# Expert 0's first 256 rows read and computed during the last group's dispatch, and scatters in two chains

## What was changed

Scatters: tile m's scatter of the first choice waits only for the one of tile m-1's first choice, and the second likewise, on two counters; the last group's scatters have a counter of their own. Places: with the third group, VectorE adds to expert 0's base for the fourth group what the expert lacks to 256 rows, so that its first 256 slots hold nothing of the fourth group (the largest count takes that in). Expert 0: its first 256 rows and its b2 are read by SyncE when the first 24 scatters have landed; once the flag is known, TensorE turns these two tiles and does both layers over them. Then the other 320 rows, read behind all 32 scatters, are turned and computed. The weights of expert 1 are requested behind the late turns. The buffers of the experts' stage are laid out earlier in the program, at the same addresses. The other experts keep their two halves of 288 columns; expert 1's turns are spread differently over expert 0's second layer. The work at the end of attention (`FILLED_END`) is spread from step 20 of the last pair on instead of step 21.

```diff
+            if g == 2:
+                for m in range(12):
+                    r = e.matmul(bank[:, 32:40], c_ones128b, f_ms[:, m * 8:(m + 1) * 8],
+                                 start=(m == 0), stop=(m == 11))
...
+                if i == 2:
+
+
+                    e.wait_ge(S["gz"], 1)
+                    e.tensor_scalar(out=f_tot[:, 0:1], in0=bank[:, 32:33], scalar1=-1.0,
+                                    scalar2=float(EARLY), op0=ALU.mult,
+                                    op1=ALU.add).then_inc(S["gpx"], 1)
+                    e.wait_ge(S["gpx"], 1)
+                    e.tensor_scalar(out=f_pad[:, 0:1], in0=f_tot[:, 0:1], scalar1=0.0,
+                                    scalar2=None, op0=ALU.max).then_inc(S["gpad"], 1)
                 if i == 3:
-                    e.tensor_reduce(f_cnt[:, 0:1], bank[:, 32:40], axis=AX.X,
-                                    op=ALU.max).then_inc(S["gcn"], 1)
+                    e.wait_ge(S["gio"], 1)
+                    e.tensor_tensor(out=f_tot, in0=bank[:, 32:40], in1=f_pad,
+                                    op=ALU.add).then_inc(S["gtt"], 1)
...
                     weigh_dve(e, i)
-                else:
+                if i == 2:
+                    e.wait_ge(S["gpad"], 1)
+                    emptied(e, 8, "p", 2)
+                    e.tensor_scalar(out=c_iota[:, 8:40:8], in0=c_iota[:, 8:40:8],
+                                    scalar1=f_pad[:, 0:1], scalar2=None,
+                                    op0=ALU.add).then_inc(S["gio"], 1)
...
+            for k in range(2):
+                e.wait_ge(S[f"sc{k}"], 16 * 12)
+            e.wait_ge(S["av"], 1024)
+            e.dma_start(out=f_rows.rearrange("p (j f) -> p j f", f=XW // 2)[:, 0:EARLY // 128, :],
+                        in_=xbuf[0:EARLY, :].rearrange("(j p) f -> p j f", p=128)).then_inc(
+                            S["rowa"], 16)
+            for oh in range(2):
+                e.dma_start(out=f_b2[0][oh],
+                            in_=b2[0:1, oh * 512:(oh + 1) * 512].broadcast_to((128, 512))
+                            ).then_inc(S["b20"], 16)
+
+        def scattered(e):
+            for k in range(2):
+                e.wait_ge(S[f"sc{k}"], 16 * 12)
+            e.wait_ge(S["scl"], 16 * 8)
...
                         if g < 3 and m:
 
-                            e.wait_ge(S["sc"], 16 * (2 * m + k))
+                            e.wait_ge(S[f"sc{k}"], 16 * m)
                         e.indirect_dma_start(
                             out=xbuf[:], out_offset=bass.IndirectOffsetOnAxis(
                                 ap=f_du[k][:, m:m + 1], axis=0),
                             in_=xr_w[:, m * XW // 2:(m + 1) * XW // 2],
-                            in_offset=None).then_inc(S["sc"], 16)
+                            in_offset=None).then_inc(S[f"sc{k}" if g < 3 else "scl"], 16)
...
+            scattered(e)
             for ex in range(NEXP):
                 if ex:
                     e.wait_ge(S["xtr"], NJ * ex)
-                    e.wait_ge(S["wsel"], ex)
-                e.dma_start(out=f_rows.rearrange("p (j f) -> p j f", f=XW // 2)[:, 0:4, :],
-                            in_=xbuf[ex * OWN:ex * OWN + 512, :].rearrange(
-                                "(j p) f -> p j f", p=128)).then_inc(S["rows"], 16)
+                    e.wait_ge(S["wsel"], ex + 1)
+                first = 0 if ex else EARLY
+                e.dma_start(out=f_rows.rearrange("p (j f) -> p j f", f=XW // 2)[
+                    :, first // 128:4, :],
+                    in_=xbuf[ex * OWN + first:ex * OWN + 512, :].rearrange(
+                        "(j p) f -> p j f", p=128)).then_inc(S["rows"], 16)
                 e.dma_start(out=f_rows.rearrange("p (j f) -> p j f", f=XW // 2)[0:part, 4, :],
                             in_=xbuf[ex * OWN + 512:ex * OWN + cap, :]).then_inc(S["rows"], 16)
                 if ex >= 2:
                     e.wait_ge(S["ya"], 2 * NJ * (ex - 1))
-                for oh in range(2):
+                for oh in range(2 if ex else 0):
                     e.dma_start(out=f_b2[ex % 2][oh],
                                 in_=b2[ex:ex + 1, oh * 512:(oh + 1) * 512].broadcast_to(
                                     (128, 512))).then_inc(S[f"b2{ex % 2}"], 16)
...
+        def group(ex, g, cap):
+            first = cap // 2 if ex else EARLY
+            return (first, cap - first) if g else (0, first)
+
         def turn_slots_pe(e, ex, j, cap):
             k = ex * NJ + j
             rows = 128 if j < 4 else cap - 512
-            if j == 0:
+            if k == 0:
+                e.wait_ge(S["rowa"], 16)
+            elif k == EARLY // 128:
+                e.wait_ge(S["rows"], 32)
+            elif j == 0:
                 e.wait_ge(S["rows"], 32 * (ex + 1))
...
+                    if ex == 0 and g == 1:
+                        for j in range(EARLY // 128, NJ):
+                            turn_slots_act(e, 0, j, cap)
+
+
+                        e.wait_ge(S["fu"], UNITS)
+                        scattered(e)
+                        e.dma_start(out=f_w1[1], in_=w1h[1]).then_inc(S["wb1"], 16)
+                        e.dma_start(out=f_w2[1], in_=w2h[1]).then_inc(S["wb2"], 16)
...
         def slots_pe(e, cap):
-            half = cap // 2
+
+            early = EARLY // 128
             emptied(e, 8, "p", 3)
-            for j in range(NJ):
+            for j in range(early):
+                turn_slots_pe(e, 0, j, cap)
+            e.wait_ge(S["wa1"], 16)
+            e.wait_ge(S["xev"], early)
+            first_layer_pe(e, 0, 0, cap)
+            e.wait_ge(S["wa2"], 16)
+            for j in range(early):
+                second_layer_pe(e, 0, j, cap)
+            for j in range(early, NJ):
                 turn_slots_pe(e, 0, j, cap)
             for ex in range(NEXP):
                 wsem = "wb" if ex % 2 else "wa"
                 e.wait_ge(S[wsem + "1"], 16 * (ex // 2 + 1))
                 e.wait_ge(S["xev"], NJ * (ex + 1))
-                for g in range(2):
-                    for hf in range(16):
-                        n = (ex * 2 + g) * 16 + hf
-                        if n >= 4:
-                            e.wait_ge(S["h"], n - 3)
-                        for d in range(8):
-                            r = e.matmul(
-                                pb[n % 4][:, 0:half],
-                                f_w1[ex % 2][:, d * HID + hf * 128:d * HID + (hf + 1) * 128],
-                                f_xT[:, d * cap + g * half:d * cap + (g + 1) * half],
-                                start=(d == 0), stop=(d == 7))
-                        r.then_inc(S["hmm"], 1)
+                for g in range(2) if ex else (1,):
+                    first_layer_pe(e, ex, g, cap)
                 e.wait_ge(S[wsem + "2"], 16 * (ex // 2 + 1))
-                for j in range(NJ):
-
-                    e.wait_ge(S["h"], ex * 32 + (16 if (j + 1) * 128 <= half else 32))
-                    if j == 4 and cap == 576:
-
-                        k = (ex * NJ + j) * 2
-                        e.wait_ge(S["ya"], k - 2)
-                        for hf in range(16):
-                            for oh in range(2):
-                                r = e.matmul(
-                                    pb[4 + (k + oh) % 4][oh * 64:(oh + 1) * 64, :],
-                                    f_hT[:, hf * cap + 512:(hf + 1) * cap],
-                                    f_w2[ex % 2][:, hf * D + oh * 512:hf * D + (oh + 1) * 512],
-                                    start=(hf == 0), stop=(hf == 15))
-                        r.then_inc(S["ymm"], 2)
-                        continue
-                    for oh in range(2):
-                        k = (ex * NJ + j) * 2 + oh
-                        if k >= 4:
-                            e.wait_ge(S["ya"], k - 3)
-                        for hf in range(16):
-                            r = e.matmul(
-                                pb[4 + k % 4],
-                                f_hT[:, hf * cap + j * 128:hf * cap + (j + 1) * 128],
-                                f_w2[ex % 2][:, hf * D + oh * 512:hf * D + (oh + 1) * 512],
-                                start=(hf == 0), stop=(hf == 15))
-                        r.then_inc(S["ymm"], 1)
+                for j in range(0 if ex else early, NJ):
+                    second_layer_pe(e, ex, j, cap)
 
                     if ex + 1 < NEXP:
-                        if j == 1:
-                            e.wait_ge(S["h"], ex * 32 + 32)
-                            turn_slots_pe(e, ex + 1, 0, cap)
-                        elif j in (2, 3):
-                            turn_slots_pe(e, ex + 1, 2 * j - 3, cap)
-                            turn_slots_pe(e, ex + 1, 2 * j - 2, cap)
+                        e.wait_ge(S["h"], ex * 32 + 32)
+                        if ex:
+                            turns = {1: (0,), 2: (1, 2), 3: (3, 4)}.get(j, ())
+                        else:
```

(148 more changed lines are left out.)

## The program it belongs to

```python
x = x + attention(layernorm(x))                    # 16 heads, rotary, x: (4, 4096, 1024)
xt = layernorm(x).reshape(-1, 1024)
w, idx = top_k(xt @ Wg.T + bg, 2);  w = softmax(w, axis=1)
h = relu(einsum("td,ehd->eth", xt, W1) + b1[:, None, :])
y = einsum("eth,eoh->eto", h, W2) + b2[:, None, :]
comb = (one_hot(idx, 8) * w[..., None]).sum(axis=1)
x = x + einsum("eto,te->to", y, comb)
```

## The kernel as it stood

| what | value |
|---|---|
| median of 3 runs (lowest, highest) | 2017.49 us (2013.57, 2021.53) |
| the profiled execution: its time, its span | 2016.01 us, 2014.2 us |
| TensorE matmul busy | 1778.4 us, 88% of the span |
| ScalarE busy | 1363.0 us, 68% |
| VectorE busy | 820.5 us, 41% |
| GpSimd busy | 195.8 us, 10% |
| DMA | 252.94 MB, mean 126 GB/s |
| granted TensorE clock, mean of the core | 0.953 |

### Its profile

How to read it: one execution, slowest core, us unless ns; L and a number is a source line. 1 busy time by engine, 2 the same in 40 slices (tenths; PEclk the granted TensorE clock), 3 DMA queues, 4 the chain that set the end, 5 groups by cost and what they waited for, 6 DMA issues and landing times. The chain is left out here.

```text
span 2014.2 us, 42176 instructions; the slowest of 8 cores (2003.6 to 2014.2 us)
## 1 busy us (share of the span) xinstructions
PE 1778.4 (88%) x14392; PEld 802.0 (40%) x14392; DVE 820.5 (41%) x1653; ACT 1363.0 (68%) x1439; POOL 195.8 (10%) x259
## 2 busy tenths in 40 slices
PE   1869999999999999999999888885159999999997
PEld 1542332333333333333332222222145666556664
DVE  4854544545445445545435425654302111221122
ACT  4669989999999999999999886663032233223330
POOL 0110000010000010000000000011301001110011
PEclk9989989999999999999999998986579999999999
DMA  9535475576566475475495662425367777768533
GB/s 264 148 66 95 80 103 87 92 104 101 91 99 99 82 114 101 77 110 97 72 148 85 137 133 94 132 80 178 126 195 207 199 216 168 201 168 230 147 48 48
DMA packets 87452, 252.94 MB, mean 126 GB/s; under 512 B 26689, under 2 KB 45250, under 8 KB 84546
## 3 DMA queue, kind: packets, MB, share of 16 engines
q0 software_dynamic: 48624, 115.26, 36.5%
q1 hardware_dynamic: 34864, 69.56, 11.3%
q10 hardware_dynamic: 3746, 65.28, 10.0%
HBM read 274.00 MB, written 116.93 MB: 194 GB/s over the span
## 5 line engine op out<-in xcount | busy, mean ns | idle before, releaser
L1165 ACT ACTIVATE arena<-PB,arena 128x1024 bf16<-128x1024 f32 x1024 | 1100.7, 1114 | 133.4 <-PE PB L1039 105.4
L1039 PE MATMUL PB<-arena 64*128 64x512 bf16 x2048 | 405.7, 392 | 40.6 <-ACT arena L1165 38.6
L1056 PE MATMUL PB<-arena 128*64 128x512 bf16 x2048 | 409.4, 407 | 3.3 <-ACT arena L1165 3.3
L1039 PEld LDWEIGHTS PB<-arena 64*128 64x128 bf16 x2048 | 101.8, 93 | 399.5 <-issue 398.4
L1520 PE MATMUL PB<-arena 128*128 128x288 bf16 x2048 | 253.5, 287 | 0.8 <-ACT arena L1469 0.8
L395 PE MATMUL PB<-arena 128*64 128x512 bf16 x1536 | 231.6, 386 | 20.9 <-DVE arena L443 14.2
L1591 DVE TENSOR_TENSOR arena<-arena,PB 128x512 f32<-128x512 f32 (+1 forms) x80 | 54.9, 687 | 432.2 <-PE PB L1548 410.3
L1495 ACT ACTIVATE arena<-PB,arena 128x288 bf16<-128x288 f32 x256 | 128.3, 501 | 145.8 <-PE PB L1520 145.4
L1548 PE MATMUL PB<-arena 128*128 128x512 bf16 x1024 | 224.6, 379 | 0.0
L1520 PEld LDWEIGHTS PB<-arena 128*128 128x128 bf16 x2048 | 200.3, 98 | 54.7 <-issue 3.9
L1056 PEld LDWEIGHTS PB<-arena 128*64 128x64 bf16 x2048 | 109.2, 107 | 226.1 <-issue 226.1
(11 more groups left out here) (132 smaller groups left out, 1165.8 us busy)
## 6 DMA issues: line engine op xcount, KB each, us to landing
w1h<-w1t POOLq DMA_DIRECT2D x64, 512.0 KB, 6.5
w2h<-w2t POOLq DMA_DIRECT2D x64, 512.0 KB, 6.5
arena<-w2h ACTq DMA_DIRECT2D x8, 4096.0 KB, 20.3
arena<-w1h ACTq DMA_DIRECT2D x7, 4096.0 KB, 16.0
arena<-x_roll SPq DMA_DIRECT2D x48, 512.0 KB, 6.7
arena<-arena SPq DMA_DIRECT2D x168, 64.0 KB, 3.4
xbuf<-blank POOLq DMA_DIRECT2D x8, 1290.0 KB, 14.1
arena<-xbuf SPq DMA_DIRECT2D x8, 1032.0 KB, 20.7
```

Source lines behind the costliest of these rows:

```text
L1039: r = e.matmul(pb[(n % 2) * 2 + hp], a_kT[p % 2][hp * 64:(hp + 1) * 64, js * 128:(js + 1) * 128], a_qT[p % 2][hp * 64:(hp + 1) * 64, qc * ...
L1056: r = e.matmul(pb[4][hp * 64:(hp + 1) * 64, :], a_v[p // 2 % 2][:, v0:v0 + 64], a_p[n % NP][:, hp * 512:(hp + 1) * 512], start=(js == 0), ...
L1165: e.activation(out=a_p[n % NP], in_=PB[:, (n % 2) * 1024:(n % 2 + 1) * 1024], func=AF.Exp, bias=s_bias[:, p:p + 1]).then_inc(S["exp"], 1)
```

## Expected

TensorE's idle gap before expert 0 was taken as bound by a chain of transfers. Starting at 1441.5 instead of 1479.4 gains 38 us, less 3 to 4 for second turns and hand-overs, about 34: 1983 us, range 1976 to 1994.

## Timing with the edit

Slower: a run takes 0.9% more time than it did.

The changed kernel takes 2036.5 us in the median of 4 runs (2034.4 to 2037.9), the kernel before 2018.6 us beside it: a ratio of 1.009, 95% interval 1.0067 to 1.0113. It is slower by about 18 us, where 34 us less was forecast. Where one of a kernel's runs had a die at a lower clock, its median is given with that run and the ratio leaves the run out.

The account below looks back on a forecast made before the run.

Parts of the forecast that it names:

- a chain of transfers: Between routing and expert 0, group scatters, then the row read, keep TensorE idle: it works 0.16 us of 45.
- scatters in pairs: At the third group's scatters: two chains let them end some 20 us sooner than 1447.0.
- the last group's left at the flag: Fourth group's scatters start about 11 us earlier, at the flag cast at 1436.0; second read usable near 1468, not 1479.
- the forecast 1433 to 1438: Expert 0's first 256 rows are read by about 1433 to 1438 us, some 10 us behind the third group's last scatter.
- the start at 1441.5 us: TensorE starts expert 0 at about 1441.5: flag at 1436.0, a microsecond and a half of VectorE steps, 4 us for the branch.
- The branch term: Between flag and first turn: 4 us, estimated from 4.8 us in the chain of waits between landing rows and first turn.
- no new wait opens: At expert 0's late rows: early work ends near 1475, after the rest has landed at 1468, so TensorE does not wait.
- the later experts simply shift: Behind expert 0: later experts are TensorE-bound and move earlier by the gain, about 34 us.
- the early work moves out of the path whole: Expert 0's first two tiles, 14.6, 14.0, 2 and 2 us, leave the path behind 1479.4; second turns and hand-overs cost 3 to 4.
- The strongest way to no gain: TensorE at half clock through early work (60 us instead of 33) and expert 1's weights late: about 2012 us.

## Looking back

### Why the prediction was wrong

The prediction took TensorE's idle stretch of 45 us between routing and expert 0 to be a chain of transfers, forecast that scatters in pairs would shorten it and that two tiles of expert 0 would be computed in it from 1441.5 us on, and came to 34 us less. The kernel became 18 us slower.

- **What held.** In pairs, the third group's scatters ended 23 us sooner (last one at 1424.1 instead of 1447.0, 20 were forecast), the last group's left at the flag, and the early rows were requested at 1428.7 and landed 4.5 us later, at 1433, inside the forecast 1433 to 1438. With the pairs alone the kernel took 2005.5 us against 2018.3 (ratio 0.994, 0.9926 to 0.9954).
- **The first step that failed: the start at 1441.5 us.** The prediction let TensorE go on when the flag is known, plus 4 us for a branch. But the flag is read in the program's second block, and no engine leaves the first block before GpSimd's drain is over, which lies behind the very scatters that the early work was meant to overlap. The drain ended at 1456.1, the flag was loaded at 1456.4, and the first turn came at 1466.15, not at 1441.5. With the last eight scatters issued in the second block instead, the engines passed at 1440.0, the first turn came at 1450.6, and the time was 2020.8 us, 16 less. The branch term too was too small: from TensorE's load of the flag to the first turn it is 9.7 us, not 4. In the kernel before it was 14.4 us (1465.0 to 1479.4), and the 4.8 us that the term was taken from are only what was left of it when the rows had landed.
- **So the early read won nothing.** At 1466.15 the late rows, requested at 1457.7, had landed as well (1461.8 and 1464.4). Pairs without any early work had their first turn at 1466.4.
- **The second step that failed: no new wait opens, and the later experts simply shift.** The prediction checked expert 0's late rows, which did land before the first turn, and put nothing for expert 1's. The main cause of the loss is a wait of 25.2 us on TensorE, from 1531 to 1556, for expert 1's rows. Cutting expert 0 in two moved its last turn, and with it the request for the next rows (one buffer), from 1484.7 to 1502.8, while their use stayed at 1531. Expert 1's weights, 8 MB, were put behind the same late turns, and 4 MB of expert 2 followed at 1523.1 before the rows had landed. The rows took 49 to 53 us; before, beside 8 MB, 31 to 33, with 47 us until their use. With the weights requested behind the early turns the rows landed in 8 to 10 us, the wait was gone, and the kernel took 2010.1 us, 26 less than the changed kernel and 8 less than the one before (ratio 0.996, 0.9944 to 0.9975). With only the 4 MB held back the wait fell to 12.0 us (2025.4 us).
- **The third, smaller: the early work moves out of the path whole.** It was to shift 33 us of work and to cost 3 to 4. Without the wait, the stretch from the first turn to expert 1's first layer is 1545.7 - 1467.7 = 78.0 us against 72.1 with expert 0 in one piece: 5.9 us for the split. Of them 2.7 are in the first layer (16.33 + 19.22 us against 32.83) and 2.0 are two hand-overs from ScalarE's ReLU to the second layer (0.93 and 1.09 us) that one piece doesn't have; the other 1.2 is not taken apart.
- **The strongest way to no gain** was told as half clock through the early work and weights that come late, at 2012 us. The granted clock was 1.00 from 1475 to 1500 us, through most of the early work. The late request was the right suspect, but what came late for it were the rows beside the weights, and it cost 25 us, which took the sign with it.

The sum by the trace: the start 13.3 us sooner, the wait 25.2, the split and the restart behind the wait 8.0 (105.2 - 72.0 - 25.2): 19.9 us later, where the spans differ by 20.1. With the last eight scatters in the second block and expert 1's weights requested behind the early turns, together, the kernel took 1999.0 us (ratio 0.9908, 0.9891 to 0.9925): the mechanism forecast is there, but worth 6.5 us over the pairs alone, since expert 0's late rows then come beside the weights (a wait of 5.0 us) and the split still costs.

### What to carry to other kernels

Before work is put into a gap of an engine, look at what lets that engine into the program text where the work stands: the end of a block is a wait for all engines, and for GpSimd's drain behind its last scatter, and no wait in the code shows it. When a stage is cut in two, follow every request that hangs on its last piece (the next rows, the next weights): it moves later while its use does not. A small read with a near use should not be requested together with megabytes that are used later: here requesting the large ones earlier took 26 us off, and holding one of the three back 11.

### What the runs showed of the hardware

GpSimd's drain at the end of a block follows the landing of its last indirect scatter. In the five kernels that scatter the last group in the first block it ended 6.7 to 11.8 us behind the start of that scatter (7.4 before, 9.9 after, 7.1 with the pairs alone, on the slowest core), but 2.87 us behind its landing on 33 of the 36 cores whose trace records that landing, and 2.99 to 3.35 on the other three. With the last group moved, the drain ended 8.1 to 8.7 us behind its last scatter's start and 3.6 to 5.1 behind the landing, so the landing is not all that it takes.

From TensorE's load of the flag to the first turn it took 14.4 us before, 9.7 after and 10.4 with the last group moved. The branches take 45 to 54 ns in the trace; ScalarE's stretches of 4.2 and 5.8 us behind them are charged to nothing. The Trainium skill, Advanced Engine Details and Errata, section Control Flow Timing, gives a compare-and-branch about 108 ns; the trace has half of that for the instruction, and neither accounts for the microseconds behind it. The trace of the DMA queues has something there: transfers of 8 and 16 KB on the two queues of the kind "instruction". In the changed kernel 12 of them run from 1458.3 to 1465.8 us, in two bursts, and the first turn follows 0.4 us behind the last; from 1438 to 1456, when the engines wait, there is none. In the kernel before, 12 run in two bursts from 1467.5 to 1478.1, the second from 1474.5 on, about when the rows landed (1474.6). All seven kernels have 11 to 14 of them between the block's end and the first turn, on every core. That looks like the loading of the second block's program; that the engines wait for it is not shown, since no run changed it.

A read of 576 rows of 2 KB landed in 6 to 10 us with no weights beside it (all cores of the kernel with the weights requested early), in 28 to 39 us beside 8 MB of weights, and in 43 to 53 us beside 12 MB: in each case about when the large transfers were over (beside 8 MB the last rows at 1518.2 and the last weights at 1517.0 us before, 1544.2 and 1540.8 with 4 MB held back; beside 12 MB 1555.9 and 1555.5). The transfers in the changed kernel from 1480 to 1560 us, by queue (packets, MB, share of 16 engines):

```profile
q10 hardware_dynamic: 432, 12.58, 47.3%
...
q1 hardware_dynamic: 896, 1.71, 7.7%
```

The rows' queue (q1, which carries the rows and expert 1's b2) got 896 small packets through beside 432 large ones. The Trainium skill, DMA: Bandwidth & Descriptors, section Queues, rings and completion order, says that each engine goes round between its queues and changes only at packet boundaries; a queue of small packets then moves few bytes for each turn, which agrees with these rows; that this is what holds the rows was not tried apart.

The seams cost granted clock as well (1.00 is 2.4 GHz, 0.50 is 1.2 GHz). In the changed kernel (start:end us, length, TensorE busy, clock, DMA share, GB/s):

```profile
1500.00:1504.00 4.00, 2.06 (x29) 1.00 0.54 100
1504.00:1508.00 4.00, 4.00 (x20) 0.61 0.73 214
1508.00:1524.00 16.00, 15.12 (x111) 0.99 1.00 284
...
1531.00:1556.00 25.00, 0.00 (x0) 0.59 0.96 303
1556.00:1561.00 5.00, 4.87 (x27) 0.65 0.01 2
```

Behind 4 us of late turns, in which TensorE was half busy, the next 4 us ran mostly at the low level, and again behind the wait for rows. With the weights requested early the 4 us behind the late turns were at 0.64: this is a part of the 5.9 us that the split costs.
